# Dispatch stage of a soft mixture of experts: its steps spread over batches, six logits banks, one bank for turns

### What is the reference?

```python
x = _layernorm(layernorm(x), norm_g, norm_b)        # two normalisations, one after the other
logits = einsum('bnd,esd->bnes', x, se)             # 256 tokens x 1024 slots a batch
dispatch = softmax(logits, axis=1)                  # over tokens
combine = softmax(logits.reshape(B, N, -1), -1)     # over slots
slots = einsum('bnd,bnes->besd', x, dispatch)
...                                                 # the experts on the slots, then combine @ result
```

### Which lines change?

Logits go through a ring of six banks, and all turns (x, the dispatch quarters, the token maximum, the row sums) through one bank, the slots product through one bank instead of two. The loops run over 32 quarters plus 7 steps; in step n the logits of quarter n, the turn of quarter n-1 and a part of the slots of quarter n-3 are done. The shift and the combining exponentials of a batch come in the second step of the next, x is turned in the last step of the batch before. The two normalisations are merged: the second variance is computed from the first one and its root, and both roots are multiplied ahead of one pass over x.

```diff
-        st_ps = [pb(f"st{q}", [P, 2, SEQ]) for q in range(QUARTERS)]
-        turn_ps = [pb(f"turn{i}", [P, 4, P]) for i in range(2)]
-        slot_ps = [pb(f"slot{i}", [P, HALF]) for i in range(2)]
+        st_ps = [pb(f"st{n}", [P, 2, SEQ]) for n in range(RING)]
+        turn_ps = pb("turn", [P, 4, P])
+        slot_ps = pb("slot", [P, HALF])
...
+        turn_order = [("x", 0)]
+        for n in range(STEPS + AHEAD):
+            b, q = divmod(n, QUARTERS)
+            turn_order += [("x", b + 1)] * (q == 3 and b + 1 < BATCH)
+            turn_order += [("sum", b - 1)] * (q == 3 and 0 <= b - 1 < BATCH)
+            turn_order += [quarter(n - 1)] * (quarter(n - 1) is not None)
+            turn_order += [("top", b - 1)] * (q == 0 and 0 <= b - 1 < BATCH)
...
+            def roots(b):
+                pool.wait_ge(seed_ready, b + 1)
+                newton_rsqrt(pool, newton_step, NEWTON_STEPS * b, rstd[:], half_v[:], nwt[:], three_halves[:])
+                pool.wait_ge(second_seed, b + 1)
+                newton_rsqrt(pool, second_step, NEWTON_STEPS * b, rstd2[:], half_v2[:], nwt[:], three_halves[:])
+                pool.tensor_tensor(rstd[:], rstd[:], rstd2[:], ALU.mult).then_inc(scale_ready, 1)
...
+            for b in range(BATCH + 1):
+                if b + 2 < BATCH:
+                    roots(b + 2)
+                if b >= 1:
+                    add_up(b - 1)
+                if b + 2 < BATCH:
+                    gain(b + 2)
...
+            turn_hi(0)
+            for n in range(STEPS + AHEAD):
+                b, q = divmod(n, QUARTERS)
+                if q == 1 and 0 <= b - 1 < BATCH:
+                    for part in range(QUARTERS):
+                        combine_exp(b - 1, part)
+                if n < STEPS:
+                    dispatch_exp(b, q)
+                if q == 3 and b + 1 < BATCH:
+                    turn_hi(b + 1)
+                part = quarter(n - 3)
+                if part is not None:
+                    slots_take(part[0], part[1] // 2, part[1] % 2)
+                if quarter(n - 1) is not None:
+                    dispatch_take(*quarter(n - 1))
...
             def logits(b, q):
...
                 if q == 0:
-                    pe.wait_ge(*emptied("x", b))
-                if b >= 1:
-                    pe.wait_ge(comb_exp, QUARTERS * (b - 1) + q + 1)
+                    pe.wait_ge(turn_free, emptied("x", b))
+                if n >= RING:
+                    pe.wait_ge(comb_exp, n - RING + 1)
...
+            turn_x(0)
+            for n in range(STEPS + AHEAD):
+                b, q = divmod(n, QUARTERS)
+                if n < STEPS:
+                    logits(b, q)
+                if q == 1 and 0 <= b - 1 < BATCH:
+                    for part in range(QUARTERS):
+                        shift(b - 1, part)
+                if q == 3 and b + 1 < BATCH:
+                    turn_x(b + 1)
+                part = quarter(n - 3)
+                if part is not None:
+                    slots(part[0], part[1] // 2, part[1] % 2)
+                if q == 3 and 0 <= b - 1 < BATCH:
                     add_rows(b - 1)
...
+                if quarter(n - 1) is not None:
+                    turn_dispatch(*quarter(n - 1))
+                if q == 0 and 0 <= b - 1 < BATCH:
+                    turn_top(b - 1)
...
+            def second_root(b):
+
+                dve.wait_ge(newton_step, NEWTON_STEPS * (b + 1))
+                at = 5 * b
+                dve.tensor_tensor(half_v2[:], rstd[:], rstd[:], ALU.mult).then_inc(root_step, 1)
...
+            turn_lo(0)
+            for n in range(STEPS + AHEAD):
+                b, q = divmod(n, QUARTERS)
+                if n < STEPS:
+                    slot_max(b, q)
+                    token_max(b, q)
+                if q == 0 and b + 2 < BATCH:
+                    statistics(b + 2)
+                if q == 1 and b + 2 < BATCH:
+                    second_root(b + 2)
+                if q == 2 and b + 2 < BATCH:
+                    normalise(b + 2)
+                if q == 3 and b + 1 < BATCH:
+                    turn_lo(b + 1)
+                if q == 3 and 0 <= b - 1 < BATCH:
                     row_sums(b - 1)
...
+                if n < STEPS:
+                    divide(b, q)
+                if q == 0 and 0 <= b - 1 < BATCH:
+                    place_top(b - 1)
```

More of the change, by code:

```diff
@@ L1968, in dispatch_tokens @@
     XH = 3
+    RING = 6
     with ExitStack() as ctx:
@@ L1998, in dispatch_tokens @@
         part1 = sb("part1", [P, SEQ])
-        top = sb("top", [P, SEQ])
+        top = [sb(f"top{i}", [P, SEQ]) for i in range(2)]
         neg_top = sb("neg_top", [P, NT])
@@ L2006, in dispatch_tokens @@
         rstd = sb("rstd", [P, NT])
+        half_v2 = sb("halfv2", [P, NT])
+        seed_bits2 = sb("seedb2", [P, NT], I32)
+        rstd2 = sb("rstd2", [P, NT])
         nwt = sb("nwt", [P, NT])
@@ L2022, in dispatch_tokens @@
         newton_step = sem("newton_step")
-        norm_step = sem("norm_step")
+        second_seed = sem("second_seed")
+        second_step = sem("second_step")
+        root_step = sem("root_step")
+        scale_ready = sem("scale_ready")
+        norm_done = sem("norm_done")
         gained = sem("gained")
@@ L2029, in dispatch_tokens @@
         turn_full = sem("turn_full")
-        turn_free = [sem(f"turn_free{i}") for i in range(2)]
+        turn_free = sem("turn_free")
         xt_hi_done = sem("xt_hi_done")
@@ L2046, in dispatch_tokens, with quarter, logits_bank, filled @@
         x_dram = x_in.rearrange("b (t p) d -> b p t d", p=P)
[L2048 to L2053, removed]
-        turn_no = {job: n for n, job in enumerate(turn_order)}
[L2056 to L2069, removed]
+        STEPS = QUARTERS * BATCH
+        AHEAD = 7
+        def quarter(n):
+            return divmod(n, QUARTERS) if 0 <= n < STEPS else None
+        def logits_bank(b, q):
+            return st_ps[(QUARTERS * b + q) % RING]
+        turn_order = [("x", 0)]
[5 more added lines that the diff above has]
+            turn_order += [("top", b - 1)] * (q == 0 and 0 <= b - 1 < BATCH)
+        turn_no = {job: n for n, job in enumerate(turn_order)}
+        def filled(*job):
+            return turn_no[job] + 1
+        def emptied(*job):
+            return turn_no[job] + 1
         block = ctx.enter_context(nc.Block())
@@ L2080, in load @@
                 if b >= 2:
-                    sp.wait_ge(norm_step, 2 * (b - 1))
+                    sp.wait_ge(norm_done, b - 1)
                 sp.dma_start(x_sb[b % 2][:], x_dram[b]).then_inc(x_loaded[b % 2], 16)
@@ L2105, in _, with gain @@
             pool.wait_ge(constant_set, 3)
[L2107 to L2111, removed]
+            def roots(b):
[4 more added lines that the diff above has]
+                pool.tensor_tensor(rstd[:], rstd[:], rstd2[:], ALU.mult).then_inc(scale_ready, 1)
+            def gain(b):
                 xh = xh_sb[b % XH]
                 pool.wait_ge(weights_in, 48)
-                pool.wait_ge(norm_step, 2 * b + 2)
+                pool.wait_ge(norm_done, b + 1)
                 pool.tensor_tensor(xh[:], xh[:], g_sb[:].unsqueeze(1).to_broadcast([P, NT, D]),
@@ L2130, in add_up @@
                 pool.tensor_tensor(part1[:], part2[:, 0, :], part2[:, 1, :], ALU.add).then_inc(sum_step, 1)
-            normalise(0)
-            normalise(1)
-            for b in range(BATCH):
+            for b in range(2):
+                roots(b)
+                gain(b)
+            for b in range(BATCH + 1):
                 if b + 2 < BATCH:
-                    normalise(b + 2)
-                add_up(b)
+                    roots(b + 2)
[3 more added lines that the diff above has]
+                    gain(b + 2)
         @block.scalar
@@ L2141, in slots_take @@
             def slots_take(b, half, k):
-                n = 4 * b + 2 * half + k
-                act.wait_ge(slots_done, n + 1)
-                src = slot_ps[k][:].rearrange("p (i r s) -> p i r s", r=2, s=SLOTS)
+                act.wait_ge(slots_done, 4 * b + 2 * half + k + 1)
+                src = slot_ps[:].rearrange("p (i r s) -> p i r s", r=2, s=SLOTS)
                 for r in range(2):
@@ L2149, in slots_take, with turn_hi @@
                 ins.then_inc(slots_taken, 1)
+            def turn_hi(b):
+                act.wait_ge(turn_full, filled("x", b))
+                act.activation(xt_hi[b % 2][:], turn_ps[:].rearrange("p (k t) n -> p k (t n)", k=KD), ACT.Copy)\
+                   .then_inc(xt_hi_done, 1)
             def dispatch_exp(b, q):
@@ L2154, in dispatch_exp @@
                 act.wait_ge(max_done, n + 1)
-                act.wait_ge(top_step, 8 * b + 2 * q + 2)
+                act.wait_ge(top_step, 2 * n + 2)
                 if n >= 2:
-                    act.wait_ge(turn_full, filled((q - 2) % QUARTERS, b if q >= 2 else b - 1))
+                    act.wait_ge(turn_full, filled(*quarter(n - 2)))
                 for j in range(2):
```

(159 more changed lines are left out.)

### What does the profiler show before the change?

How to read it: one execution, slowest core, us unless ns; L and a number is a source line. 1 busy time by engine, 2 the same in 40 slices (tenths; PEclk the granted TensorE clock), 3 DMA queues, 4 the chain that set the end, 5 groups by cost and what they waited for, 6 DMA issues and landing times. The chain is left out here.

```text
span 1728.0 us, 24802 instructions
## 1 busy us (share of the span) xinstructions
PE 1414.0 (82%) x7660; PEld 1083.2 (63%) x7661; DVE 811.2 (47%) x1632; ACT 578.9 (34%) x1244; POOL 566.2 (33%) x746
## 2 busy tenths in 40 slices
PE   6999999150899999998259999457778699999988
PEld 4666666150688888887235565245555577777777
DVE  2555665361223233333256665256564266666621
ACT  1333333010222233332114555224444455555400
POOL 3111120238055555400253353233432443343300
PEclk8999999655899999999559999678889899999999
DMA  2000000624133333101645553221101123223235
GB/s 79 18 17 18 17 23 7 226 74 157 37 101 100 101 99 103 49 30 35 129 74 87 99 83 51 76 78 31 61 25 50 63 79 115 82 79 118 74 104 158
DMA packets 93746, 129.92 MB, mean 75 GB/s; under 512 B 9202, under 2 KB 72114, under 8 KB 91634
## 3 DMA queue, kind: packets, MB, share of 16 engines
q1 hardware_dynamic: 85842, 95.49, 20.5%
q0 software_dynamic: 7552, 33.56, 6.0%
q10 hardware_dynamic: 288, 0.07, 0.0%
HBM read 87.15 MB, written 29.10 MB: 67 GB/s over the span
## 5 line engine op out<-in xcount | busy, mean ns | idle before, releaser
L2510 POOL TENSOR_TENSOR l1fe_w_lo<-l1f_stage,l1fe_w_hi 128x768 fp32r<-128x768 f32 x64 | 119.1, 1863 | 171.8 <-ACT l1fe_w_hi L2530 171.8
L1929 DVE TENSOR_TENSOR l0f_prod<-l0f_silu,l0f_u 128x512 f32<-128x512 f32 x78 | 53.7, 688 | 257.7 <-ACT l0f_silu L1648 254.4
L1648 ACT ACTIVATE l0f_silu<-l0f_g 128x512 f32<-128x512 f32 x78 | 46.7, 599 | 229.4 <-PE l0f_u L1673 229.4
L2645 DVE TENSOR_TENSOR l1fe_h_lo<-l1fe_prod,l1fe_h_hi 128x512 fp32r<-128x512 f32 x64 | 89.2, 1394 | 50.5 <-ACT l1fe_h_hi L2548 50.5
L60 POOL TENSOR_TENSOR l_nwt<-l_rstd 128x2 f32<-128x2 f32 x48 | 9.4, 196 | 307.4 <-DVE l_rstd L92 304.9
L434 ACT ACTIVATE l_prob<-l_score,l_nmax 128x256 f32<-128x256 f32 x128 | 59.4, 469 | 127.9 <-DVE l_nmax L629 71.2
L1581 POOL TENSOR_TENSOR l0f_w_lo<-l0f_stage,l0f_w_hi 128x2048 fp32r<-128x2048 f32 x21 | 96.5, 4594 | 1.7
L1287 DVE TENSOR_REDUCE l_nm<-l_s 128x4 f32<-128x1024 f32 x64 | 78.1, 1220 | 39.8 <-PE l_s L1170 39.8
L1671 PE MATMUL l0f_yp<-l0f_w_hi,l0f_ht_hi 128*128 x312 | 94.3, 302 | 0.2 <-ACT l0f_y L1642 0.2
L2565 PE MATMUL l1fe_y<-l1fe_w_hi,l1fe_h_hi 128*128 128x256 f32 x256 | 77.2, 301 | 17.2 <-DVE l1fe_h_lo L2645 16.0
L1673 PE MATMUL l0f_yp<-l0f_w_lo,l0f_ht_hi 128*128 x312 | 88.0, 282 | 0.0
(11 more groups left out here) (311 smaller groups left out, 3947.3 us busy)
## 6 DMA issues: line engine op xcount, KB each, us to landing
l0f_stage<-in_L_ffn_w_gate_up POOLq DMA_DIRECT2D x16, 1024.0 KB, 5.1
l0f_stage<-in_L_ffn_w_down POOLq DMA_DIRECT2D x8, 1024.0 KB, 6.4
l1f_stage<-in_L_ffn_Wg SPq DMA_DIRECT2D x16, 512.0 KB, 5.0
l1f_stage<-in_L_ffn_Wu SPq DMA_DIRECT2D x16, 512.0 KB, 5.9
l1f_stage<-in_L_ffn_Wd SPq DMA_DIRECT2D x16, 512.0 KB, 6.8
l1f_comb<-l1fd_combt SPq DMA_DIRECT2D x8, 1024.0 KB, 4.9
l0f_sorted_x<-l0f_zeros SPq DMA_DIRECT2D x1, 4992.0 KB, 18.3
l0f_rows<-l0f_sorted_x SPq DMA_DIRECT2D x39, 128.0 KB, 2.1
```

The lines of the kernel that those rows point to most:

```text
L2510: pool.tensor_tensor(w_lo[s][:, part], stage[s][:, part], w_hi[s][:, part].bitcast(F32), ALU.subtract).then_inc(w_lo_done, 1)
L2645: dve.tensor_tensor(h_lo[i][:], prod[i][:], h_hi[i][:].bitcast(F32), ALU.subtract)\
```

### What were the times without the change?

| | |
|---|---|
| median of 3 runs | 1723.91 us (1723.47 to 1723.93) |
| profiled execution, its own time | 1729.64 us |
| its span | 1728.0 us |
| PE / DVE / ACT / POOL busy over the span | 82% / 47% / 34% / 33% |
| granted TensorE clock, mean | 0.90 |

### What did the forecast say?

A chain across engines, with TensorE idle while waiting, was taken to bound each batch. Savings of 24.5 us over seven batches and about 2 before the first, less about 1.5 in the drain, gave 1723.9 - 25 = 1699 us, range 1680 to 1718.

### Faster or slower?

The kernel needs nearly the same time, 0.32% less.

The changed kernel takes 1719.0 us (median of 8 runs, 1716.0 to 1722.9) against 1724.2 us before in the same comparison: a ratio of 0.9968, interval 0.9954 to 0.9982. It is faster by 0.3%, about 5 us. The two profiled executions differ by 6.8 us (spans of 1728.0 and 1721.2 us): 3.8 us lie in the stage of the change, and 2.9 us ahead of it, where the two kernels run the same code.

A forecast was written before the change was run, and what follows sets the result against it.

The forecast's parts named there:

- The direction: Whole kernel: faster by over 0.2% at chance 0.86, within 0.2% at 0.05, slower at 0.09.
- 0.8 us a batch: Eight-batch stage: added because GpSimd's work still lies over VectorE's, after a divide that took 2.24 us in such a place.
- as it is or better: TensorE's clock: left unchanged or better, since its idle pieces would get shorter than 3.62 us.
- The four steps: Quarters of a batch: top's turn and statistics 5.8 us, combining 5.2, last 4.1, x's turn and row sums 7.0; 22.1 together.
- The alternative on the slow side: One turn bank holds every quarter 7.0 us: batch 28 us, kernel about 1735 us; slower was given 0.09.
- Merged normalisations: Before the first batch: two normalisations lose a pass each, saving about 2 us.
- The longer drain: Last batch: gives back about 1.5 us.
- The saving of 3.5 us: Each of seven batches, which follow one another every 26.4 us: 3.5 us saved, 24.5 us in all.

### Why was the prediction wrong?

**The direction was right, the size was not.** Forecast were 1699 us, in a range from 1680 to 1718; measured were 1719.0 us, 5 us less than before instead of 25. The sign hung on a narrow balance: up to the sixth batch the stage gained 10.9 us, and in the last two batches it lost 7.1 of them.

**The main cause: GpSimd's large instructions now lie where VectorE reads and writes SBUF, and VectorE stands still for them.** The prediction charged this with 0.8 us a batch, by a division of 2.24 us that it had read before. That is the term that failed. Before, GpSimd added up the combining weights at the turn of two batches, while VectorE waited or read PSUM, and the two normalising instructions never took over 416 ns each. The change moved the adding up into the third of the four quarter steps of a batch (a step runs from one slot maximum to the next), right onto the normalisation: the pair took 3.69 us instead of 0.73. The division behind it took 1.96 us instead of 0.62, under GpSimd's gain. That second collision is not new: before, it met the division of the fourth quarter, the 2.24 us that the prediction had read. Rows of the kernel before (a timeline, then the tile view), which show the old places:

```profile
1262.54 0.73 DVE L2335 TENSOR_SCALAR l1fd_xh<-l1fd_x,l1fd_mv,l1fd_rstd 128x256 f32<-128x256 f32 x2
1263.44 1.27 POOL L2115 TENSOR_TENSOR l1fd_xh<-l1fd_xh,l1fd_g 128x512 f32<-128x512 f32 x1 [4.85 <-DVE l1fd_xh L2335]
...
1269.80 2.36 POOL L2124 TENSOR_TENSOR l1fd_part<-l1fd_combt 128x1024 f32<-128x1024 f32 x1 [3.74 <-ACT l1fd_combt L2176]
```

```profile
L2335 DVE TENSOR_SCALAR l1fd_xh<-l1fd_x,l1fd_mv,l1fd_rstd x16: 406/407/414, 1115.0 to 1290.3; 128x256 f32<-128x256 f32 x16
```

With GpSimd's adding up cut to two columns the kernel took 1701.8 us; with its gain and bias cut as well 1683.1 us and a full batch 20.72 us instead of 26.29. With all of the work, merely cut into pieces of 256 elements, it took 1695.9 us. The collisions thus cost 5.6 us a full batch (26.29 - 20.72), seven times what was charged: 3.8 us in the third step (7.40 against 3.56), where VectorE stands still, and 1.6 us in the fourth (8.73 against 7.12), where the granted clock was lower. The run with gain and bias cut also takes away the old collision with the division, so the 5.6 us are more than the change added.

**The collision also kept TensorE's clock down.** The prediction left the clock "as it is or better" because the idle pieces would be shorter than 3.62 us. That reason failed: VectorE's lateness gave TensorE 5.19 us of idling. The clock itself stayed about as it was (0.83 to 0.89 in the five full batches, 0.87 to 0.90 before); what was lost is the rise to 1.00 (the upper level, 2.4 GHz), which four of the five had without collisions. After the 5.19 us four row-sum matmuls took 1.02 us; where the wait was 1.36 us, they took 0.61. The wait just before does not settle it alone: with the adding up cut, the same matmuls took 0.61 us in three batches and 1.01 us in two, always after 3.10 us of waiting, and 0.91 us after 2.32 us in one batch with the work in pieces. The fourth step's fall from 8.73 to 7.12 us without collisions is this: from its slot maximum to the row sums it took 3.83 us with the collisions and 3.84 us without.

**The chain itself was estimated well.** The four steps were forecast at 5.8, 5.2, 4.1 and 7.0 us, 22.1 in all; without collisions they took 5.55, 4.48, 3.56 and 7.12 us, 20.7 in all. The step with the turn of the token maximum and the combining step came at 5.69 and 4.47 us even with them; the third, 7.40 us, has the collision in it, and the fourth, 8.73 us, lies behind it. That the fourth came close to its 7.0 us without collisions is in part luck: it took 6.8 us at a granted clock of 1.00, to which the prediction's sum did not raise it, and 8.37 us in the one full batch of that run where the clock fell.

**The one turn bank was not the limit.** With the row sums moved to a logits bank the kernel took 1711.9 us; that takes 1.2 us off a batch, and TensorE still waited 4.52 us for VectorE to read x's low part out of the bank. With that bank as it is, but GpSimd's large instructions cut, a batch lost 5.6 us. The alternative on the slow side, a batch of 28 us because every quarter is held for as long as the slowest, did not come: the steps kept different lengths.

**The start was right, the end was not.** Merged normalisations were put at 2 us before the first batch; 2.4 us were measured (35.43 to 33.07). The longer drain was put at 1.5 us; it was 6.2 us (25.25 to 31.40). Half of that lies ahead of the last slot maximum: the last batch's four slot maxima spread over 15.4 us instead of 12.3, and over 13.6 with GpSimd's large instructions cut, so 1.8 us of it is again a collision, of the adding up with a division (2.82 us). The other half lies behind: 16.0 us from the last slot maximum to the last row sums, before the change 12.9. There the last turn of the token maximum starts 6.6 us after that slot maximum (1331.91 - 1325.33) and before the change 2.0 us after it (1337.05 - 1335.10): it now stands behind row sums, slots and two quarters in TensorE's order. That this place is what made the second half longer is argued from the trace; no run changed it.

**One more size was off.** The saving of 3.5 us was taken against the mean batch of 26.4 us, which mixes in the shorter first and last ones; a full batch took 27.43 us before. Without collisions it saved 6.7 us (27.43 - 20.72), more than forecast. The seventh batch (batch 6), which has no x left to normalise, took only 21.42 us before, so 3.5 us were not to be had there: it took 20.39 us with GpSimd's large instructions cut, and 22.39 us in the changed kernel, where a division met the adding up and took 2.81 us.

### What carries over to other kernels?

When a change of order moves work on GpSimd, look at which VectorE instructions will run beside it. For the form that was held up here (TENSOR_SCALAR in float32 from SBUF to SBUF), charge each with the rest of the GpSimd instruction that it meets: two of 0.4 us took 3.69 us beside additions of 2.38 and 1.26 us. Where they cannot be kept apart, cutting GpSimd's instructions into pieces can pay: here the addition took longer (2.95 us for 2.38 us) and the kernel got 23 us shorter. Such a delay can count twice where TensorE idles behind it: after 5.19 us of idling the row sums took 1.02 us instead of 0.61, and the granted clock over that whole step was 0.71 instead of 1.00.

### What did the runs show of the hardware?

VectorE's and GpSimd's instructions took turns. In the changed kernel the longest normalising instruction took 2.36 us. In the batch shown the first one, started at 1220.60, ended at 1222.95, 0.15 us after GpSimd's addition (1220.42 to 1222.80); the pair ended at 1224.29, 0.15 us after GpSimd's next one (1222.88 to 1224.14). GpSimd lost little: its gain took 1.31 us instead of 1.26. Tile view of the changed kernel (ns min/median/max, first and last start us):

```profile
L2363 DVE TENSOR_SCALAR l1fd_xh<-l1fd_x,l1fd_mv,l1fd_rstd x16: 406/1420/2357, 1110.9 to 1275.3; 128x256 f32<-128x256 f32 x16
```

The Trainium skill's page "SBUF — State Buffer", section "SBUF: two separate sides", says that VectorE and GpSimd share one port pair as an exclusive lock held for a whole instruction, for VectorE instructions in a two-port mode or, against a GpSimd instruction that reads SBUF, with two SBUF inputs. The traces agree, though no trace shows the mode: 3.69 us for the pair beside whole instructions, 1.42 us beside pieces, and an undisturbed 0.68 us for the maximum that reads PSUM.

That cutting GpSimd's additions up would gain more (23 us) than removing the adding up alone (17 us) was not expected. The traces offer this reason, which no run separates: the pieces freed the division from gain and bias too (1.37 us), while the removal laid both onto it (2.57 us).
